# Ordering the two matmuls of each stationary tile on TensorE: high and low part adjacent instead of eight and eight

## The diff under test

The two loops over a step's tiles become one. For each tile and column group the 400-column matmul on xh is followed at once by the 200-column matmul on xl, into the same bank. The wait for xl moves from the middle of the step to its start. The number of matmuls, the operands of each, and the signal at the end of the step stay.

```diff
                 pe.wait_ge(xh_ready, s.n + 1)
+                pe.wait_ge(xl_ready, s.n + 1)
                 for a in range(s.tiles):
                     t = s.t0 + s.stride * a
                     for c in range(GROUPS):
                         nc.tensor.matmul(ps[:, acc_bank(s.layer, c), 0:2 * MAPS], xh[0:s.k, buf_h, a, c * P:(c + 1) * P],
                                          w[s.layer][0:s.k, t, :, :].rearrange("p h n -> p (h n)"),
                                          start=s.first and a == 0, stop=s.last and a == s.tiles - 1, skip_group_check=True)
-                pe.wait_ge(xl_ready, s.n + 1)
-                for a in range(s.tiles):
-                    t = s.t0 + s.stride * a
-                    for c in range(GROUPS):
                         mm = nc.tensor.matmul(ps[:, acc_bank(s.layer, c), 0:MAPS], xl[0:s.k, buf_l, a, c * P:(c + 1) * P],
                                               w[s.layer][0:s.k, t, 0, :], start=False, stop=s.last and a == s.tiles - 1, skip_group_check=True)
                 mm.then_inc(x_used, 1)
```

## The program it belongs to

```python
e = jnp.stack([tbl_0[ids[:, 0]], ..., tbl_39[ids[:, 39]]], axis=1)   # (512, 40, 32)
h = e
for i, (W, bias) in enumerate(params):                               # three layers of 200 maps
    x = jnp.einsum('bhd,bmd->bhmd', h, e).reshape(B, -1, D)          # 1600, 4000, 4000 products
    y = jax.nn.relu(jnp.einsum('oi,bid->bod', W, x) + bias[None, :, None])
    if i != n_layers - 1:
        h, direct = jnp.split(y, 2, axis=1)
    else:
        direct = y
    outs.append(direct)
z = jnp.concatenate(outs, axis=1).sum(-1)
h = jnp.maximum(jnp.concatenate([z, dense_ctx], axis=1) @ W_top1 + b_top1, 0.0)
h = jnp.maximum(h @ W_top2 + b_top2, 0.0)
y = h @ W_top3
```

## Baseline

| | before |
|---|---|
| time, median of 3 runs (lowest to highest) | 2857.7 us (2856.33 to 2861.61) |
| profiled execution: its time / its span | 2859.03 us / 2857.4 us |
| granted TensorE clock, mean | 0.991 |
| TensorE matmul busy | 2796.0 us (98%) |
| VectorE busy | 2728.0 us (95%) |
| ScalarE busy | 1896.1 us (66%) |
| line 638, 400-column matmuls | 9088, 1880.9 us |
| line 645, 200-column matmuls | 9088, 1188.3 us |

### Its profile

The page is one execution under the profiler, slowest core; times in us unless marked ns, Lnnn a source line. Parts: engine busy times, 40 slices in busy tenths (PEclk is TensorE's granted clock), DMA queues, the critical chain, the costliest instruction groups (busy, mean ns, idle before and its releaser), DMA issues.

```text
span 2857.4 us, 64055 instructions
## 1 busy us (share of the span) xinstructions
PE 2796.0 (98%) x19048; PEld 2780.5 (97%) x19048; DVE 2728.0 (95%) x2516; ACT 1896.1 (66%) x5570; POOL 493.6 (17%) x457
## 2 busy tenths in 40 slices
PE   3999999999999999999999999999999999999998
PEld 3999999999999999999999999999999999999996
DVE  5999999999999999999999999999999999999993
ACT  3666666666667666667666666666666666666663
POOL 5876676666100000000000000000000000000000
PEclk8999999999999999999999999999999999999998
DMA  6333333333322322323323223323323323223310
GB/s 189 87 76 82 85 77 80 85 76 81 79 67 70 76 66 71 77 67 70 77 66 72 76 66 71 76 65 71 76 66 70 77 66 71 76 66 71 76 44 1
DMA packets 233707, 211.64 MB, mean 74 GB/s; under 512 B 35516, under 2 KB 230804, under 8 KB 233423
## 3 DMA queue, kind: packets, MB, share of 16 engines
q1 hardware_dynamic: 218409, 199.09, 28.6%
q0 software_dynamic: 13760, 7.81, 1.5%
q10 hardware_dynamic: 1362, 3.17, 0.4%
HBM read 140.47 MB, written 3.93 MB: 51 GB/s over the span
## 4 chain that ended last, share of the span: by engine, by line
PE 94%; DVE 2%; SPq 1%; DMA 1%; issue 1%; ACT 0%; DVEq 0%; ACTq 0%
PE ps L638 56%; PE ps L645 34%; PE ps L657 3%; DVE xl L419 1%; DVE x L412 1%; PE ps L689 1%; SPq L318 1%; DMA x<-in_w0a 0%; SPq L311 0%; PE ps L697 0%; SPq L226 0%; DMA hr<-hr 0%; DMA yraw<-in_w 0%; DVE yraw L426 0%; DMA e_near_far<-scratch_e 0%
## 5 line engine op out<-in xcount | busy, mean ns | idle before, releaser
L638 PE MATMUL ps<-w,xh 125*128 125x400 f32 (+1 forms) x9088 | 1880.9, 348 | 44.1 <-ACT xh L497 38.5
L497 ACT ACTIVATE xh<-x 125x1024 fp32r<-125x1024 f32 (+2 forms) x1152 | 1207.9, 1049 | 721.7 <-PE ps L645 556.0
L638 PEld LDWEIGHTS ps<-w,xh 125*128 125x128 f32 (+1 forms) x9088 | 1585.7, 190 | 45.5 <-issue 38.8
L419 DVE TENSOR_TENSOR xl<-x,xh 125x1024 fp32r<-125x1024 f32 (+2 forms) x1152 | 1390.6, 1207 | 67.5 <-PE ps L645 38.5
L412 DVE TENSOR_TENSOR x<-hr,e_rep 125x1024 f32<-125x1024 f32 x1024 | 1247.8, 1219 | 12.6 <-DMA hr<-hr 12.6
L645 PEld LDWEIGHTS ps<-w,xl 125*128 125x128 f32 (+1 forms) x9088 | 1192.7, 192 | 12.8 <-DVE xl L419 12.8
L645 PE MATMUL ps<-w,xl 125*128 125x200 f32 (+1 forms) x9088 | 1188.3, 273 | 11.8 <-DVE xl L419 11.8
L534 ACT ACTIVATE ps<-ps,bias_sb 100x32 f32<-100x32 f32 x2032 | 506.1, 249 | 0.0
L534 ACT ACTIVATION_READ_ACCUMULATOR ps<-ps,bias_sb (+1 forms) x2032 | 401.1, 197 | 0.0
L257 POOL DMA_INDIRECT rows<-in_table,idx x160 | 268.0, 1675 | 67.7 <-issue 42.5
L514 ACT ACTIVATE yraw<-ps 128x400 f32<-128x400 f32 x192 | 97.1, 506 | 179.6 <-PE ps L645 179.6
(11 more groups left out here) (40 smaller groups left out, 69.2 us busy)
## 6 DMA issues: line engine op xcount, KB each, us to landing
e_rep<-scratch_e SPq DMA_DIRECT2D x512, 120.0 KB
e_near_far<-scratch_e SPq DMA_DIRECT2D x501, 120.0 KB
hr<-hr SPq DMA_DIRECT2D x512, 80.0 KB
hr<-hr SPq DMA_DIRECT2D x512, 45.0 KB
e_rep<-scratch_e SPq DMA_DIRECT2D x512, 5.0 KB
scratch_e<-rows POOLq DMA_DIRECT2D x217, 16.0 KB, 2.2
rows<-in_table,idx POOLq DMA_INDIRECT x160, 6.9
e_rep<-in_w SPq DMA_DIRECT2D x4, 400.0 KB, 6.0
```

The lines of the kernel that those rows point to most:

```text
L419: nc.vector.tensor_tensor(xl[0:s.k, s.at % LBUF, 0:s.tiles, :], x[0:s.k, s.at % XBUF, 0:s.tiles, :], xh[0:s.k, s.at % HBUF, 0:s.tiles, :]. ...
L497: nc.scalar.activation(xh[0:s.k, s.at % HBUF, 0:s.tiles, :], x[0:s.k, s.at % XBUF, 0:s.tiles, :], ACT.Copy).then_inc(xh_ready, 1)
L638: nc.tensor.matmul(ps[:, acc_bank(s.layer, c), 0:2 * MAPS], xh[0:s.k, buf_h, a, c * P:(c + 1) * P], w[s.layer][0:s.k, t, :, :].rearrange(" ...
```

## Measured

The kernel needs nearly the same time, 0.37% more.

The changed kernel takes 2867.77 us (median of 8 runs, 2866.71 to 2869.08), the kernel before 2857.53 us (8 runs). The ratio is 1.0037, with a 95% interval of 1.0027 to 1.0047: slower by some 10 us. The profiled execution spans 2866.5 us against 2857.4 us, 9.1 us more.

What follows compares the result with a forecast made beforehand. The prediction took TensorE to bound the steady part, VectorE close behind. Steps unchanged at 2.35 us plus about 3 to 5 us lost near the start gave 2861 us, between 2824 and 2870.

Steps and rivals of the forecast that it cites:

- matmuls hindering each other on one bank: Steady part: two matmuls in a row on the same bank slow each other; no size given; slower by over 0.2%: 0.27.
- VectorE's margin: Steady part: VectorE, busy 2366 of 2400 us, keeps its 1.4% margin; if it broke, slower; slower by over 0.2%: 0.27.
- The pair's cost: TensorE's steady steps: a high and a low matmul still cost 185 + 109 = 294 ns, eight pairs the same 2.35 us.
- The start: Near the start, two steps' high blocks now run behind the wait for the low part: about 3 to 5 us later.
- The rival with the bank: TensorE's steps: sharing a bank saves 18 ns per high matmul, 0.14 us a step, about 2824 us; faster by over 0.2%: 0.29.

## Afterwards

### Why the prediction was half right

The forecast was 2861 us, between 2824 and 2870, with a difference within 0.2% as the likeliest outcome (0.44). The measured 2867.77 us lies in the range, but 0.37% on the slower side. That it lies in the range is partly luck: the terms added up to 2861 to 2863 us, nothing was reckoned that would lead to 2870, and the two ways to a slower kernel that were named (matmuls hindering each other on one bank, VectorE's margin) are not what happened.

**Main cause.** Of the 9.1 us between the two profiled executions, 6.0 are in the main loop: each of its 30 passes takes 86.053 us where it took 85.853. TensorE sets the pass, without a gap and at a granted clock of 1.00, and its start-to-start distances sum to 0.2 us more in the new order of the matmuls. It is neither the separate wait instruction (without it a pass took 86.053 us) nor the early wait (the old blocks with both waits first took 85.853 us). Nor is it a price of alternation as such: alternating with the low matmul one pair behind took 85.787 us, and the five alternating orders lie between that and 86.053 us, the two block orders at 85.853 and 86.147. The old blocks with nothing but their tiles reversed lost more than the change did. So the loss is that of one particular sequence of tiles. What in the sequence shifts the distances stayed open: a reversed step changes the addresses of moving weights and stationary tiles together, and they were not tried apart.

The two traces narrow it. Averaged over 24 passes, the steps inside layers 1 and 2, with no transpose or other layer beside them, take four lengths in turn in the old order (2357, 2346, 2335 and 2343 ns) and two in the new one (2362 ns with odd tiles of the weights, 2344 ns with even ones), the same in both layers. The low parts lie in three buffers in turn, which fits neither pattern; the high parts lie in four, but the second unit of a pass starts two buffers on and shows the same lengths. That speaks for the tiles of the weights that a step reads, or for something that carries over from step to step; it is not shown.

**The pair's cost: right in size, and the step that failed.** The prediction took 185 ns for a high and 109 ns for a low matmul, and held that a pair still costs 294 ns if the distance to the next depends only on the one that streams. The two distances did not stay: they became 202 and 92 ns, so they depend on the matmul before as well. Their sum stayed to within 0.23% of the pass. The step that failed is to put the pair's cost at no change, read from rows that are rounded to 10 ns a start: it measured 0.2 us more over 36 steps, 5.6 ns a step of 2.35 us. That this adds up to 6.0 us, more than the 0.2% bound of 5.7 us, could only be seen over whole passes.

On the weight load, the Trainium skill ("TensorE: Matmul & The Clock Gate", LDWEIGHTS) has columns divided by 1.2 as its nanoseconds, from which 107 ns is an estimate for 128 columns. The trace of before is near it: a low matmul behind a low one took 112 ns on average (108 to 116). But behind a high one it took 92 ns, less than the estimate, and no run changed the width of the stationary tile, so that the load sets these distances is not shown.

**The start: right in size, wrong in place.** The prediction wanted 3 to 5 us from the wait moved ahead of the high block, at two steps that stood for the low part 6.65 and 2.76 us. The start did cost 2.9 us, 0.42 of it a later first input in that execution. But 1.88 us arose in the very first unit, where the high block used to run while VectorE still formed the low part: from first product to first sum it took 9.56 us before, 11.44 us after, 11.22 us with the old blocks and only the wait moved, and 9.92 us with the old order put back for that unit alone. From there the delay reached the weights of layer 2, which were 2.57 us late when the two steps came. Those added about 0.3 us: the transposes behind the first began 2.48 us late (71.31 against 68.83 us), and once past the second TensorE was 2.76 us late (transposes at 102.03 against 99.27 us). The last 0.2 us came with the new order on the way to the loop. Behind both steps TensorE had stood 0.43 and 0.64 us for VectorE's sum in the kernel before, so that TensorE alone did not set the time there.

**VectorE's margin: right.** The prediction expected VectorE's margin of 1.4% to hold. It did: VectorE was busy for 847.62 of 860.53 us in ten passes, a margin of 1.5%, with TensorE never idle.

**The rival with the bank: wrong.** The strongest way to a faster kernel was that 18 ns of a high slot of 185 belong to going to the other bank. With all neighbours but two of a step on one bank a pass took 85.880 us, with all on the other bank 86.053; 0.14 us a step would have been 5 us a pass. Nor does the slower way that was named show, neighbours on one bank hindering each other: the order with the most of them is the faster of these two, by 0.17 us. A bank effect smaller than the 0.29 us by which reversed tiles alone moved a pass is not excluded.

### What to carry to other kernels

Where one engine sets a loop with no gap, measure a change over ten whole passes of the loop, from one marker to the same marker; that resolved 1 ns in 85,853 where the time scattered by 2 to 6 us. Before a difference of 0.3% is laid to the idea of a change, try a neutral variation of the order, such as reversed tiles: here it moved a pass of the old kernel by more than the change did (0.294 against 0.200 us). A wait that was moved ahead of work cost most here where the pipeline was still empty, so look at the very first unit, and not only at the longest waits.

### What the runs showed of the hardware

A matmul's distance to the next depended on its kind and on the kind before it: a high one took 181 ns behind a high one and 202 ns behind a low one, a low one 112 ns behind a low one and 92 ns behind a high one, in blocks and in alternation alike. Over a pair the shift cancels, to about 1 ns. These are means: in the kernel before, high ones behind high ones took 176 to 185 ns by their place in the pass, each place the same in every pass to about 1 ns.

A pass repeats to about a nanosecond, and the orders tried gave passes from 85.787 to 86.147 us, with the same matmuls and a granted clock of 1.00. Adding or dropping a separate wait instruction in each step did not move it at all (86.053 us with and without in the new order, 85.853 us in the old).
